# The third spare bank of the second attention goes from score blocks to blocks of the maxima, with new tables of the order of work

## The chip, the cores and the metric

One Trainium2 chip, one core of it. The metric is the time of one execution in device microseconds; three runs of the kernel before gave 1648.42, 1652.50 and 1653.64 us, median 1652.5.

## What is computed

```
h = emb[tokens] + pe                      # 16 x 512 tokens, 256 wide, float32
h = h + attn(layernorm(h))                # 16 heads x 16, over the 16 entries of the first axis, DoRA weights
h = h + ffn_attn(layernorm(h))            # 16 heads x 16, over the 512 tokens of an entry
# ffn_attn: q, k, v, out = x @ Wm + gated sum of rank-16 experts (top 2 of 8 for each batch entry) + bias
# both: softmax(q k^T) v, one exp for each score
```

## The kernel before

The program runs two stages of the same code, `attention(False, ...)` and then `attention(True, ...)` (from line 648), each over 16 items of 512 tokens. Ahead of the first lies `setup` (weights), between the two lies `gating` (the experts' gates). An item has four groups of four heads. In the first stage a group has 4 score blocks and an item 16; in the second a group has 16 and an item 64. A score block of the second stage is one product of 58 x 128 by 58 x 512 (line 713, `score_block`) into one bank of PSUM, and its exponential is one instruction of ScalarE (line 896, `exponent`). The maximum of each row, which the exponent needs subtracted, comes from a product of its own, computed two groups ahead (line 723, `max_block`) into another bank, and from one reduction of VectorE (line 962). The maxima of a group are then split into two halves on GpSimd (`split_maxima`, lines 1113 to 1116), turned on TensorE (`m`, line 789), copied by VectorE (line 971) and written by SyncE's queue into rows of `qstack` (`md`, line 1195), so that the score product itself subtracts them. In the first stage the same pair is four small products each (lines 715 and 725). A score product waits until the exponential that last read its bank is done (`exp_done`, `score_back` blocks ago), a maximum until the reduction that last read its bank is done (`max_done`, `max_back` blocks ago). The first block of a group also waits for the group's rows from DRAM (`d_read`) and for its maxima (`d_max`).

Everything else of an item is placed between the pairs: `pv` (probabilities by values, lines 778/781, into `ctxp`), `x` (turn of the context, 796), `ct0/ct1` (turn of the normalised context, 806), `o0/o1` (output projection, 853), `t0/t1` (turn of the tokens, 821), `q0 ... k1` (projections, 836), `v0/v1` (values, 853), `wq ... wo` (the item's expert weights, 865), `pl` (pooling). ScalarE has the copies that go with them: `ctxS` (904), the high part of q and k (911), `ctxT` and `hnT` (920). VectorE has the normalisation (977/981), the low parts (988), the values (997), `hout` (1008), the weights (1019) and in the first stage the layer norms (1035, 1038, 1051). GpSimd has `cs` (split of the context, 1124/1126), `vc` (values to `vp`, 1075), `rb` (bias on the residual, 1081), `uq ... uo` (experts scaled, 1089 to 1095), `wsq ... wso` (weights split, 1131/1133), `hs/xs` (1139), `nm` (1148/1150), `pg` (gather of four embedding tiles, 1104) and `pa` (positions added, 1155). SyncE's queue has `sw` and `sr` (q and k written to DRAM and read back spread, 1178 and 1190), `md` (1195), `rs` (residual load, 1205), `prep` (1211 to 1217), `ps` (store of the embedded tokens, 1221), `st` (1229) and `s2` (1233).

The order on every engine is written by hand, in strings. `FIRST` and `SECOND` hold one table for each engine: `12:k0_/1/0` puts the first half of k0 of the next item (1) behind the pair of block 12. `START` holds what comes ahead of the first item. For GpSimd and SyncE, which have no pairs, a block number only gives an order. `BANKS` says which of three further banks, T, A and B, each product of the tables uses. There are eight banks in all: two for scores, two for maxima, `ctxp`, T, A, B. `EXTRA` hands T to one of the pairs' two products in a stage, and the tables of that stage then use A and B only:

```
        self.score_bank, self.score_back = turns(4 * self.blocks, 3 if EXTRA[second] == "sc" else 2)
        self.max_bank, self.max_back = turns(4 * self.blocks, 3 if EXTRA[second] == "mx" else 2)
...
        scores = sc + [bank["T"]] if EXTRA[second] == "sc" else sc
        maxima = mx + [bank["T"]] if EXTRA[second] == "mx" else mx
```

Every engine runs its own list in order, and an instruction that waits holds all that stands behind it on that engine.

Of the kernel before, what the change touches and what calls it, by code (L numbers as in the profile page):

```python
# [64 lines left out]
FIRST = dict(
    PE="""0:pv/-1/3.0,m/0/1 2:x/-1/3 3:q1_/1/0,q1/1/0,v0_/1/0 4:v0/1/0,ct1/-1/0 5:m/0/2,o0_/-1/0,o0/-1/0,o1_/-1/0,o1/-1/0
    6:pv/0/0.0,k1_/1/0 7:x/0/0,k1/1/0 8:v1_/1/0,v1/1/0 9:pv/0/1.0,m/0/3 11:x/0/1,pv/0/2.0,t0/2/0,t1/2/0
    13:m/1/0,x/0/2,q0_/2/0 14:q0/2/0,k0_/2/0 15:pl/-1/0,k0/2/0,ct0/0/0""",
    DVE="""0:m/0/1 2:x/-1/3 3:q1/1/0 4:pns/2/0,m/0/2,v0/1/0 5:o0/-1/0,o1/-1/0,lns/-1/0 7:x/0/0,lna/-1/0,pna/2/0,k1/1/0
    9:v1/1/0,m/0/3 11:x/0/1 12:m/1/0 13:x/0/2,q0/2/0 15:k0/2/0,pl/-1/0""",  # L70
    ACT="""0:pv/-1/3.0 3:q1/1/0,ct1/-1/0 5:pv/0/0.0 7:k1/1/0 8:hs/-1/0,xs/2/0 9:pv/0/1.0 11:pv/0/2.0,t0/2/0,t1/2/0 13:q0/2/0
    15:k0/2/0,ct0/0/0""",
    POOL="""0:cs/-1/3 2:mh/0/2,vc/0/3,nm/0/0,mh/0/3 4:rb/0/0 6:hs/-1/0 8:xs/2/0,mh/1/0 9:pg/3/0 10:cs/0/0 11:cs/0/1
    12:vc/1/0,cs/0/2 14:mh/1/1,vc/1/1,vc/1/2,pa/3/0""",
    SP="""0:sr/0/3 1:md/0/1,sw/1/0 2:sr/1/0 5:rs/0/0 6:ps/2/0 7:prep/3/0 9:md/0/2 10:st/-1/0,sr/1/1 11:sw/1/1,md/0/3
    13:sr/1/2,s2/-1/0 14:md/1/0""",
)
SECOND = dict(
    PE="""1:pv/-1/3.3 3:m/0/1,q0_/1/0 5:q0/1/0 7:x/-1/3 9:pv/0/0.0 11:pv/0/0.1 12:k0_/1/0 14:k0/1/0 15:ct1/-1/0 17:pv/0/0.2
    18:pv/0/0.3 20:o0_/-1/0,m/0/2 22:o0/-1/0 23:o1_/-1/0 24:pv/0/1.0 26:o1/-1/0,wv_/1/0 28:pv/0/1.1 29:wv/1/0,k1_/1/0  # L80
    31:k1/1/0 32:q1_/1/0,q1/1/0 34:pv/0/1.2 36:x/0/0 37:pv/0/1.3 39:m/0/3 40:pv/0/2.0 42:wq_/2/0,wq/2/0,v0_/1/0 44:x/0/1
    45:v0/1/0 47:pv/0/2.1,pv/0/2.2 49:pv/0/2.3 51:wo_/0/0 52:wo/0/0,v1_/1/0 53:v1/1/0,t0/2/0 54:pv/0/3.0 56:m/1/0,t1/2/0
    57:x/0/2 59:pv/0/3.1 61:wk_/2/0,wk/2/0,ct0/0/0 63:pv/0/3.2""",
    DVE="""3:m/0/1 9:x/-1/3 12:q0/1/0 18:k0/1/0 20:m/0/2 22:o0/-1/0 26:o1/-1/0 29:wv/1/0 32:k1/1/0 36:x/0/0 39:m/0/3 40:q1/1/0
    42:wq/2/0 45:x/0/1 46:v0/1/0 52:wo/0/0 53:v1/1/0 55:m/1/0 59:x/0/2 61:wk/2/0""",
    ACT="""2:pv/-1/3.3 9:q0/1/0,pv/0/0.0 10:pv/0/0.1 12:pv/0/0.2 14:k0/1/0 16:ct1/-1/0 20:pv/0/0.3 23:pv/0/1.0 29:pv/0/1.1
    30:k1/1/0 31:pv/0/1.2 37:pv/0/1.3 38:q1/1/0,pv/0/2.0 41:pv/0/2.1 47:pv/0/2.2 50:pv/0/2.3 52:pv/0/3.0 54:t0/2/0
    56:pv/0/3.1,t1/2/0 57:pv/0/3.2 63:ct0/0/0""",
    POOL="""4:cs/-1/3 7:uv/1/0 13:mh/0/2 15:uk/2/0 21:mh/0/3 29:vc/0/3 35:uo/0/0 36:uq/2/0 38:wsv/1/0 39:wsq/2/0,cs/0/0 40:mh/1/0
    41:vc/1/0 44:vc/1/1,vc/1/2 48:cs/0/1 50:wso/0/0 52:mh/1/1 57:rb/0/0,cs/0/2 59:wsk/2/0""",  # L90
    SP="""2:sr/0/3 4:md/0/1 5:prep/2/0 13:sw/1/0,sr/1/0 19:md/0/2 27:rs/0/0 35:st/-1/0 38:md/0/3,sw/1/1 43:sr/1/1 47:md/1/0
    48:sr/1/2""",
)
START = {
    False: """-1:prep/0/0,sl/0/0,sk/0/0,pg/0/0,sk/0/1,sa/0/0,pa/0/0,ps/0/0,pns/0/0,nm/-2/0,sd/0/0,pna/0/0,xs/0/0
    -1:sb/0/0,sm/0/0,prep/1/0,sn/0/0,pg/1/0,t0/0/0,t1/0/0,sq/0/0,q0_/0/0,q0/0/0,sq/0/1,k0_/0/0,k0/0/0
    -1:sw/0/0,q1_/0/0,q1/0/0,k1_/0/0,k1/0/0,sw/0/1,sr/0/0,sr/0/1,sq/0/2,v0_/0/0,v0/0/0,v1_/0/0,v1/0/0
    -1:vc/0/0,vc/0/1,vc/0/2,sr/0/2,pa/1/0,ps/1/0,sf/0/0,sz/0/0,M/0/0.0,M/0/0.1,M/0/0.2,M/0/0.3,mh/0/0
    -1:M/0/1.0,M/0/1.1,M/0/1.2,M/0/1.3,mh/0/1,m/0/0,md/0/0,pns/1/0,nm/-1/0,pna/1/0,xs/1/0,t0/1/0,t1/1/0
    -1:q0_/1/0,q0/1/0,k0_/1/0,k0/1/0,sw/1/0,prep/2/0,pg/2/0,pa/2/0,sg/0/0,sh/0/0""",  # L100
    True: """-1:prep/0/0,gm/0/0,g/0/0,t0/0/0,t1/0/0,uq/0/0,uk/0/0,uv/0/0,wq_/0/0,wq/0/0,wk_/0/0,wk/0/0,wsq/0/0
    -1:wsk/0/0,q0_/0/0,q0/0/0,k0_/0/0,k0/0/0,sw/0/0,q1_/0/0,q1/0/0,k1_/0/0,k1/0/0,sw/0/1,sr/0/0,sr/0/1
    -1:prep/1/0,wv_/0/0,wv/0/0,wsv/0/0,v0_/0/0,v0/0/0,v1_/0/0,v1/0/0,vc/0/0,vc/0/1,vc/0/2,sr/0/2,uq/1/0
    -1:uk/1/0,gz/0/0,M/0/0.0,M/0/0.1,M/0/0.2,M/0/0.3,M/0/0.4,M/0/0.5,M/0/0.6,M/0/0.7,M/0/0.8,M/0/0.9
    -1:M/0/0.10,M/0/0.11,M/0/0.12,M/0/0.13,M/0/0.14,M/0/0.15,mh/0/0,M/0/1.0,M/0/1.1,M/0/1.2,M/0/1.3,t0/1/0
    -1:M/0/1.4,M/0/1.5,M/0/1.6,M/0/1.7,t1/1/0,m/0/0,md/0/0,M/0/1.8,M/0/1.9,M/0/1.10,M/0/1.11,wq_/1/0,wq/1/0
    -1:M/0/1.12,M/0/1.13,M/0/1.14,M/0/1.15,mh/0/1,wk_/1/0,wk/1/0,wsq/1/0,wsk/1/0""",
}


# [1191 lines left out]
```

How the kernel before makes its waits and increments, by code:

```python
            def mask_rows(m, value, _):  # L365
                for i, stack in enumerate((qstack, kstack)):
                    sp.wait_ge(s_mask, i + 1)
                    if i:
                        sp.wait_ge(s_fill, 2)
                    for b in (0, HALF):
                        sp.dma_start(stack[b:b + NMASK].rearrange("r g j t -> r (g j) t"),
                                     mask_r[:, i, :].unsqueeze(1).to_broadcast([NMASK, GROUPS * GH // 2, TOK])).then_inc(s_rows, 16)
# [9 lines left out]
            def fill(m, value, i):  # L382
                nc.gpsimd.memset(kstack[HALF * i + 32:HALF * i + HALF], FAR).then_inc(s_fill, 1)
                pool.wait_ge(s_fill, i + 1)
                if i:
                    pool.wait_ge(s_w, all_loads)
# [7 lines left out]
            def link(ins):  # L394
                links[0] += 1
                ins.then_inc(s_chain, 1)
                dve.wait_ge(s_chain, links[0])
# [1 line left out]
            def constants(m, value, _):  # L399
                link(v.memset(ones[:], 1.0))
                link(v.memset(pooled[:], 0.0))
                link(v.memset(aggr[:], 1.0))
                link(v.memset(minus_half[:], -0.5))
                link(v.memset(part_sum[:, 3, 3:4], 0.0))
                link(v.memset(vp[:], 0.0))
                link(v.memset(vp[:, :, :, HD:HD + 1], 1.0))
                dve.wait_ge(s_w, all_loads)
                for i in range(2):
                    v.tensor_copy(mask_r[:, i, :], mask_f[:, i, :]).then_inc(s_mask, 1)
                link(v.tensor_copy(mean_h[:], mean_sel[:]))
```

## Time and profile before

| what | us |
| --- | --- |
| median of three runs (lowest, highest) | 1652.5 (1648.42, 1653.64) |
| the profiled execution: its time, its span | 1652.99, 1651.2 |
| granted TensorE clock over the span | 0.934 |
| busy TensorE / VectorE / ScalarE / GpSimd | 1422.7 / 1284.8 / 1106.1 / 855.8 |
| weight loads of TensorE | 658.4 |
| first pair of the second stage starts at | 738.20 |

The span is the time between the first and the last instruction, 1.8 us less than the execution's time. Busy times are sums over both stages, so the row of the busiest engine says little by itself: the two stages have to be read one by one, and in each the length of one item. A granted clock of 1 is 2.4 GHz, 0.5 is 1.2 GHz.

### The profile page before, as it was taken

Reading aid. Unit: us, or ns where it says so; the run is one execution under the profiler, and the core shown is the slowest. Engines: PE = TensorE matmul, PEld = TensorE weight load, DVE = VectorE, ACT = ScalarE, POOL = GpSimd, SP = SyncE. Lnnn points to the kernel's source line nnn. Section 1 sums busy time; section 2 is a strip of 40 time slices with the busy share of each in tenths; the row PEclk is TensorE's granted clock in tenths of the full one; section 3 lists DMA queues with packets and bytes.
Section 4 is the critical chain, followed back from the end, with each engine's and each line's share of the span. In section 5 each row is a group of like instructions: output and inputs, shape, how many; then the busy total and the mean of one; then the engine's idle time right before and its main releaser. Section 6 shows DMA issues by size and latency. Waiting matters only on the chain.

```text
span 1651.2 us, 42681 instructions
## 1 busy us (share of the span) xinstructions
PE 1422.7 (86%) x12695; PEld 658.4 (40%) x12695; DVE 1284.8 (78%) x2494; ACT 1106.1 (67%) x1749; POOL 855.8 (52%) x1726
## 2 busy tenths in 40 slices
...
GB/s 174 125 140 201 169 172 164 174 167 153 172 163 163 189 149 63 39 90 84 88 63 94 103 65 85 83 86 80 83 96 86 61 93 99 67 87 84 75 50 39
DMA packets 176823, 182.35 MB, mean 110 GB/s; under 512 B 25281, under 2 KB 168553, under 8 KB 176753
## 3 DMA queue, kind: packets, MB, share of 16 engines
...
## 4 chain that ended last, share of the span: by engine, by line
PE 46%; POOL 4%; issue 3%; DVE 2%; ACT 1%; DMA 1%; SPq 1%; POOLq 0%; DVEq 0%; ACTq 0%
PE ctxp L778 13%; PE sc L713 9%; PE mx L723 5%; PE bankT L713 3%; PE bankA L853 3%; PE bankB L853 3%; PE bankB L836 2%; PE bankA L865 2%; PE bankA L836 2%; PE bankB L796 2%; DVE mf L962 1%; PE bankA L821 1%; POOL wh_v L1133 1%; DMA qstack<-q_stack 1%; POOL uc_q L1091 1%
## 5 line engine op out<-in xcount | busy, mean ns | idle before, releaser
L962 DVE TENSOR_REDUCE mf<-mx 128x1 f32<-128x512 f32 x1024 | 662.0, 683 | 85.2 <-PE mx L723 72.9
L896 ACT ACTIVATE prob<-sc,unfit_f 128x512 f32<-128x512 f32 x688 | 453.6, 695 | 116.0 <-PE sc L713 113.7
L723 PE MATMUL mx<-kstack,qstack 56*128 56x512 f16 x1024 | 356.8, 392 | 9.3 <-DVE mf L962 4.9
L778 PE MATMUL ctxp<-prob,vp 128*32 128x512 f32 x2048 | 269.2, 604 | 0.0
L896 ACT ACTIVATE prob<-bankT,unfit_f 128x512 f32<-128x512 f32 x336 | 231.9, 690 | 27.6 <-PE bankT L713 26.2
L713 PE MATMUL sc<-qstack,kstack 58*128 58x512 f16 x688 | 245.1, 385 | 1.3 <-ACT prob L896 1.2
L896 ACT ACTIVATE prob<-sc,unfit_a 128x512 f32<-128x512 f32 x256 | 166.2, 691 | 84.4 <-PE sc L715 84.0
L964 DVE TENSOR_REDUCE mf<-mx 128x4 f32<-128x512 f32 x256 | 168.6, 680 | 55.9 <-PE mx L725 53.6
L1113 POOL TENSOR_SCALAR msmall<-mf 128x16 f32<-128x16 f32 x128 | 32.6, 255 | 328.0 <-DVE mf L962 305.6
L715 PE MATMUL sc<-qstack,kstack 58*128 58x128 f16 x1024 | 100.4, 231 | 82.4 <-issue 61.8
L1075 POOL COPY vp<-vs 128x64 f32<-128x64 f32 x512 | 94.7, 236 | 95.6 <-DVE vs L997 94.2
L904 ACT COPY ctxS<-ctxp 128x512 f32<-128x512 f32 x128 | 74.7, 583 | 95.1 <-PE ctxp L781 88.3
L713 PEld LDWEIGHTS sc<-qstack,kstack 58*128 58x128 f16 x688 | 56.5, 93 | 196.3 <-ACT prob L896 148.2
L713 PE MATMUL bankT<-qstack,kstack 58*128 58x512 f16 x336 | 128.9, 384 | 0.4 <-ACT prob L896 0.4
L715 PEld LDWEIGHTS sc<-qstack,kstack 58*128 58x128 f16 x1024 | 61.3, 99 | 137.5 <-issue 118.7
L723 PEld LDWEIGHTS mx<-kstack,qstack 56*128 56x128 f16 x1024 | 84.2, 93 | 79.1 <-DVE mf L962 69.4
L725 PE MATMUL mx<-kstack,qstack 56*128 56x128 f16 x1024 | 101.8, 232 | 5.4 <-DMA qstack<-q_stack 4.1
L853 PE MATMUL bankA<-wh_v,hnT 128*128 128x256 f16 x576 | 92.8, 313 | 9.5 <-POOL wh_v L1133 8.6
L1126 POOL TENSOR_TENSOR ctxh<-ctxn,ctxh 128x256 f16<-128x256 f32 x128 | 85.7, 669 | 19.1 <-POOL ctxh L1124 15.9
L781 PE MATMUL ctxp<-prob,vp 128*32 128x128 f32 x2048 | 80.9, 307 | 5.8 <-ACT prob L896 5.8
L1104 POOL DMA_INDIRECT emb_t<-in_emb,idx_t x64 | 63.4, 991 | 39.0 <-issue 25.6
L920 ACT COPY ctxT<-bankB 128x1024 f16<-128x1024 f16 x48 | 48.6, 1012 | 46.0 <-PE bankB L806 45.9
...
## 6 DMA issues: line engine op xcount, KB each, us to landing
kstack<-k_stack SPq DMA_DIRECT2D x256, 96.0 KB, 2.3
qstack<-q_stack SPq DMA_DIRECT2D x256, 96.0 KB, 2.3
...
res<-h_rows SPq DMA_DIRECT2D x32, 512.0 KB, 4.0
pe_t<-in_c_pe SPq DMA_DIRECT2D x16, 512.0 KB, 5.3
h_rows<-emb_t SPq DMA_DIRECT2D x16, 512.0 KB, 4.5
...
```

The source lines that it names most:

```text
L713: return mm(to[:], kstack[rows, g, jj, t * P:(t + 1) * P], qstack[rows, g, jj, :], start=True, stop=True)
L715: return mm(to[:, cols], kstack[rows, g, jj, cols], qstack[rows, g, jj, cols], start=True, stop=True)
L723: return mm(to[:], qstack[rows, g, jj, t * P:(t + 1) * P], kstack[rows, g, jj, :], start=True, stop=True)
L725: return mm(to[:, cols], qstack[rows, g, jj, cols], kstack[rows, g, jj, cols], start=True, stop=True)
L778: last = mm(ctxp[32 * j:32 * j + 32, :], vp[:, step, h, :], prob[:, at + j, :], start=(step == 0), stop=(step == ph.steps - 1))
L781: last = mm(ctxp[32 * j:32 * j + 32, cols], vp[:, i, h, :], prob[:, at + j, cols], start=True, stop=True)
L853: last = mm(bank[ph.bank_of[kind]][:, piece * D:(piece + 1) * D], src[:, kc, of_x, i * P:(i + 1) * P], Wh[a][:, kc, of_w, :], start=(kc == ...
L896: nc.scalar.activation(prob[:, at, :], scores[ph.score_bank[g * NB + k]][:], ACT.Exp, scale=unfit[fam][:, 0:1]).then_inc(s["exp_done"], 1)
L962: ins = nc.vector.tensor_reduce(to[:, j, t:t + 1], maxima[ph.max_bank[g * NB + k]][:], AX.X, ALU.max, negate=True)
L964: ins = nc.vector.tensor_reduce(to[:, j, :], maxima[ph.max_bank[g * NB + k]][:].rearrange("p (i q) -> p i q", i=NT), AX.X, ALU.max, negate ...
L1075: ins = nc.gpsimd.tensor_copy(vp[:, i, g * GH:(g + 1) * GH, 0:HD], vs[:, i, g * 64:(g + 1) * 64].rearrange("p (j e) -> p j e", j=GH))
L1126: nc.gpsimd.tensor_tensor(ctxh[:, :, low], ctxn[:, :, cols], ctxh[:, :, cols], ALU.subtract).then_inc(s["ctx_split"], 1)
```

## The change

`EXTRA` hands bank T of the second stage to the maxima, which then have three banks, and the scores two. The tables of both stages, `START` and four bank letters of the first stage and two of the second are written anew. No function changes, and no product, copy, reduction or transfer is added or removed.

```
-EXTRA = {False: None, True: 'sc'}
+EXTRA = {False: None, True: 'mx'}
...
 FIRST = dict(
...
-    SP="""0:sr/0/3 1:md/0/1,sw/1/0 2:sr/1/0 5:rs/0/0 6:ps/2/0 7:prep/3/0 9:md/0/2 10:st/-1/0,sr/1/1 11:sw/1/1,md/0/3
-    13:sr/1/2,s2/-1/0 14:md/1/0""",
+    SP="""2:sr/0/3 3:md/0/1 6:sw/1/0,sr/1/0 7:rs/0/0 9:md/0/2,sr/1/1,prep/3/0 10:sw/1/1,md/0/3 11:s2/-1/0 12:ps/2/0,sr/1/2
+    14:md/1/0,st/-1/0""",
...
 SECOND = dict(
-    PE="""1:pv/-1/3.3 3:m/0/1,q0_/1/0 5:q0/1/0 7:x/-1/3 9:pv/0/0.0 11:pv/0/0.1 12:k0_/1/0 14:k0/1/0 15:ct1/-1/0 17:pv/0/0.2
+    PE="""1:pv/-1/3.3 3:q0_/1/0,m/0/1 5:q0/1/0 7:x/-1/3 9:pv/0/0.0 11:pv/0/0.1 13:pv/0/0.2 15:k0_/1/0 17:k0/1/0,ct1/-1/0
...
 START = {
...
-    True: """-1:prep/0/0,gm/0/0,g/0/0,t0/0/0,t1/0/0,uq/0/0,uk/0/0,uv/0/0,wq_/0/0,wq/0/0,wk_/0/0,wk/0/0,wsq/0/0
+    True: """-1:gm/0/0,g/0/0,t0/0/0,uq/0/0,t1/0/0,wq_/0/0,uk/0/0,wq/0/0,wk_/0/0,wk/0/0,q0_/0/0,q0/0/0,prep/0/0
```

What it moves is seen in the order of the built programs. First TensorE in the second stage, around the turn `ct1` of the context (line 806); a pair is one row of line 713 and one of 723, and `bankT` is the bank that changes hands. Before:

```order
L806 MATMUL bankA<-identh,ctxh 128x128 x8
L713 MATMUL sc1<-qstack,kstack 128x512
L723 MATMUL mx0<-kstack,qstack 128x512
L713 MATMUL bankT<-qstack,kstack 128x512
L723 MATMUL mx1<-kstack,qstack 128x512
L778 MATMUL ctxp<-prob,vp 32x512 x4
```

and in the change:

```order
L806 MATMUL bankA<-identh,ctxh 128x128 x8
L713 MATMUL sc0<-qstack,kstack 128x512
L723 MATMUL bankT<-kstack,qstack 128x512
L713 MATMUL sc1<-qstack,kstack 128x512
L723 MATMUL mx0<-kstack,qstack 128x512
L778 MATMUL ctxp<-prob,vp 32x512 x4
```

The scores take turns on two banks instead of three, the maxima on three instead of two; between the table's rows stand at most three pairs, before and now.

Next the queue of SyncE in the first stage, from the residual load on; `qstack<-mrow` are the rows of the maxima (`md/0/2` behind `res`), `h_rows<-emb_t` is the store `ps`. Before:

```order
L1205 DMA res<-h_rows 128x1024
L1221 DMA h_rows<-emb_t 128x1024
L1216 DMA idx_t<-in_tokens 128x4
L1217 DMA pe_t<-in_c_pe 128x1024
L1195 DMA qstack<-mrow 2x8x128 x2
L1229 DMA h_rows<-hout 128x4x256
```

and in the change:

```order
L1205 DMA res<-h_rows 128x1024
L1195 DMA qstack<-mrow 2x8x128 x2
L1190 DMA kstack<-k_stack 48x2x512 x2
L1190 DMA qstack<-q_stack 48x2x512 x2
L1216 DMA idx_t<-in_tokens 128x4
L1217 DMA pe_t<-in_c_pe 128x1024
L1178 DMA q_stack<-part_q 128x2x512
L1178 DMA q_stack<-part_q 128x512
L1178 DMA k_stack<-part_k 128x2x512
L1178 DMA k_stack<-part_k 128x512
L1233 DMA xn_rows<-hnewh 128x4x512
L1221 DMA h_rows<-emb_t 128x1024
```

The maxima's rows have moved up to the residual load; the store of the embedded tokens has moved down, behind the writes of `sw/1/1`, one more `md` and the store `s2` (`xn_rows`). (The `md/0/3` between the writes and `xn_rows` has the same row as the one shown and is left out.)

Last GpSimd in the first stage, where the embedding tiles are gathered (line 1104) and the context is split (1124, 1126):

```order
+L1075 COPY vp<-vs 128x4x16 x4
 L1104 DMA emb_t<-in_emb,idx_t 128x256 x4
-L1124 CAST ctxh<-ctxn 128x4x64
-L1126 TENSOR_TENSOR ctxh<-ctxn,ctxh 128x4x64
...
+L1075 COPY vp<-vs 128x4x16 x8
+L1113 TENSOR_SCALAR msmall<-mf 128x16
+L1114 TENSOR_SCALAR mh<-mf 128x16
+L1116 TENSOR_TENSOR mh<-msmall,mh 128x16
 L1155 TENSOR_TENSOR emb_t<-emb_t,pe_t 128x1024
+L1124 CAST ctxh<-ctxn 128x4x64
+L1126 TENSOR_TENSOR ctxh<-ctxn,ctxh 128x4x64
```

The gather moved behind two splits of the context and a copy of values; the third split moved behind the addition of the positions (1155).

## Rows read from the trace of the kernel before

**Rows 1.** Windows: start and end, length; busy time (instructions) by engine; clock, DMA share, GB/s.
```profile
276.24:313.72 37.48, 29.46 (x388) 19.15 (x388) 27.27 (x63) 20.54 (x30) 24.76 (x48) 0.91 0.54 169
712.60:738.20 25.60, 20.70 (x60) 5.84 (x61) 21.57 (x34) 2.02 (x2) 7.18 (x24) 0.53 0.19 55
1024.03:1080.90 56.87, 56.31 (x408) 20.76 (x404) 50.87 (x88) 47.44 (x77) 27.55 (x63) 1.00 0.27 84
```
**Rows 2.** Timeline of TensorE in the second stage: start, us, line, tile, [idle before <-releaser].
```profile
1054.78 0.39 PE L713 MATMUL bankT<-qstack,kstack 58*128 58x512 f16 x1
...
1055.01 0.38 PE L713 MATMUL sc<-qstack,kstack 58*128 58x512 f16 x1
1055.48 0.39 PE L723 MATMUL mx<-kstack,qstack 56*128 56x512 f16 x1
...
1059.23 0.81 PE L853 MATMUL bankA<-wh_v,hnT 128*128 128x256 f16 x6 [0.47 <-POOL wh_v L1133]
```
**Rows 3.** Waits from 700 to 1640: engine, line, waited for: total us, times, longest.
```profile
PEld sc L713 <- ACT prob L896: 148.2, 257, 0.8
...
PEld mx L723 <- DVE mf L962: 69.4, 205, 1.3
```
**Rows 4.** ScalarE by line and form, 1024.03 to 1080.90: count | busy, mean ns | idle before.
```profile
L904 ACT COPY ctxS<-ctxp 128x512 f32<-128x512 f32 x4 | 2.3, 581 | 0.4 <-PE ctxp L778 0.4
L920 ACT COPY hnT<-bankA 128x1024 f16<-128x1024 f16 x2 | 2.0, 1016 | 0.0
L911 ACT ACTIVATE part_q<-bankA,bias_fq 128x512 f16<-128x512 f32 x2 | 1.4, 688 | 0.0
```
**Rows 5.** First stage: tile res, 250 to 600 (min/median/max ns, first to last start).
```profile
L1081 POOL TENSOR_TENSOR res<-res,bias_ao x9: 2483/2486/2488, 276.3 to 575.8; 128x1024 f32<-128x1024 f32 x9
```
**Rows 6.** Timeline of TensorE and of SyncE's queue, one item of the first stage.
```profile
315.82 0.28 PE L715 MATMUL sc<-qstack,kstack 58*128 58x128 f16 x1 [4.50 <-issue]
...
308.85 0.37 SPq L1205 DMA_DIRECT2D res<-h_rows  x1
309.55 0.38 SPq L1221 DMA_DIRECT2D h_rows<-emb_t  x1
...
312.08 1.11 SPq L1195 DMA_DIRECT2D qstack<-mrow  x2
```
**Rows 7.** Timeline of ScalarE, VectorE and GpSimd in the same item.
```profile
303.80 1.01 ACT L920 COPY ctxT<-bankB 128x1024 f16<-128x1024 f16 x1 [1.67 <-PE bankB L806]
...
317.57 0.74 DVE L988 SCALAR_TENSOR_TENSOR part_k<-bankB,bias_ak,part_k 128x512 f16<-128x512 f32 x1
318.23 0.68 DVE L964 TENSOR_REDUCE mf<-mx 128x4 f32<-128x512 f32 x1
...
325.50 1.10 POOL L1104 DMA_INDIRECT emb_t<-in_emb,idx_t  x1 [0.89 <-issue]
...
329.41 0.95 POOL L1104 DMA_INDIRECT emb_t<-in_emb,idx_t  x1 [0.30 <-issue]
```
**Rows 8.** GpSimd by line, 276.24 to 313.72: the other steps of the loop.
```profile
L1075 POOL COPY vp<-vs 128x64 f32<-128x64 f32 x16 | 3.0, 235 | 0.0
L1126 POOL TENSOR_TENSOR ctxh<-ctxn,ctxh 128x256 f16<-128x256 f32 x4 | 2.7, 668 | 0.7 <-POOL ctxh L1124 0.7
L1155 POOL TENSOR_TENSOR emb_t<-emb_t,pe_t 128x1024 f32<-128x1024 f32 x1 | 2.3, 2345 | 0.0
L1124 POOL CAST ctxh<-ctxn 128x256 f16<-128x256 f32 x4 | 1.6, 396 | 0.0
L1113 POOL TENSOR_SCALAR msmall<-mf 128x16 f32<-128x16 f32 x4 | 1.0, 257 | 1.2 <-DVE mf L964 1.2
```
**Rows 9.** The page's DMA issues: count, KB each, us from issue to landing.
```profile
h_rows<-emb_t SPq DMA_DIRECT2D x16, 512.0 KB, 4.5
```
**Rows 10.** Between the stages: GpSimd's start of uv, and TensorE's first projection.
```profile
692.84 0.19 POOL L1089 COPY coef_v<-coef 128x1 f32<-128x1 f32 x1
...
697.20 2.72 PE L836 MATMUL bankA<-hnT,wh_q 128*128 128x512 f16 x6 [2.72 <-POOL wh_q L1133]
```

More of the change, by code:

```diff
@@ L65 @@
 FIRST = dict(
[L66 to L74, printed above, removed]
-    SP="""0:sr/0/3 1:md/0/1,sw/1/0 2:sr/1/0 5:rs/0/0 6:ps/2/0 7:prep/3/0 9:md/0/2 10:st/-1/0,sr/1/1 11:sw/1/1,md/0/3
-    13:sr/1/2,s2/-1/0 14:md/1/0""",
+    PE="""0:pv/-1/3.0,m/0/1 1:x/-1/3 2:q1_/1/0,q1/1/0 4:v0_/1/0,ct1/-1/0,v0/1/0 5:m/0/2,o0_/-1/0,o0/-1/0,o1_/-1/0,o1/-1/0
@@ new lines @@
+    6:pv/0/0.0,k1_/1/0 7:x/0/0 8:k1/1/0 9:m/0/3,pv/0/1.0,v1_/1/0 10:v1/1/0 11:x/0/1,pv/0/2.0,t0/2/0,m/1/0 12:t1/2/0
+    13:x/0/2,q0_/2/0,k0_/2/0,k0/2/0 14:q0/2/0 15:pl/-1/0,ct0/0/0""",
+    DVE="""0:m/0/1 1:x/-1/3 2:pns/2/0 3:q1/1/0 4:m/0/2,v0/1/0,o0/-1/0 5:o1/-1/0,lns/-1/0 7:x/0/0,lna/-1/0 8:pna/2/0,k1/1/0
+    9:m/0/3,v1/1/0 11:x/0/1,m/1/0 13:x/0/2,k0/2/0 14:pl/-1/0 15:q0/2/0""",
+    ACT="""0:pv/-1/3.0 2:q1/1/0 3:ct1/-1/0 6:pv/0/0.0 7:k1/1/0 8:hs/-1/0 9:xs/2/0,pv/0/1.0 11:pv/0/2.0,t0/2/0,t1/2/0
@@ L80 @@
[L80 to L89, printed above, removed]
```

45 lines of the change are left out of this document (29 added, 16 removed).

## The prediction

> **What bounds the kernel now.** I read the windows first, one row for an item of each stage [rows 1]. In the second stage an item takes 56.87 us and TensorE reads busy for 56.31 of them at a granted clock of 1.00 (2.4 GHz); VectorE has 50.87, ScalarE 47.44. In the first stage an item takes 37.48 us by that row and (575.8 - 276.3) / 8 = 37.44 by the residual's row [rows 5], with no engine above 29.46; there the limit is a chain of waits.
>
> Then TensorE's timeline in the second stage [rows 2]. A pair of products normally follows the pair before it after 1055.01 - 1054.78 = 0.23 us, and its two products start together. In the pair that starts at 1055.01 the maximum starts 0.47 late, at 1055.48: with two banks it must wait for VectorE's reduction two blocks ago. In this item 16 of the 64 pairs have such a late start, and the delays add up to 2.40 us (the row shown is the longest). The scores, with three banks, have none. One more wait stands in the item, 0.47 for the weights `wh_v` split by GpSimd. So TensorE stands for 2.87 of 56.87 us, though it reads busy for nearly all. The waits view says the same of the weight loads: they waited for VectorE 69.4 us in 205 places, and for ScalarE far more often, 148.2 us in 257 places [rows 3], yet without a late start behind it, since TensorE then still had work.
>
> In the first stage the timeline shows one stop of TensorE per item, 4.50 us ahead of the third group's first pair [rows 6]. That pair needs the rows of the maxima, `md/0/2`, issued at 312.08, behind the residual (308.85), the store `ps` (309.55) and `prep`. TensorE goes on at 315.82, 3.7 us after the issue.
>
> **The change part by part.** The sum is made against the profiled execution, 1652.99 us, which is 0.03% above the median of 1652.5. What a measurement can tell from no change is some 0.3%, 5 us.
>
> Second stage, maxima. A third bank gives each maximum one more reduction of time, about what the late starts are short of: they average 2.40 / 16 = 0.15 us, the longest is 0.47, and a reduction takes some 0.68 (the first stage's has the same input, [rows 7]). I take the 2.40 as gone, and the 0.47 for `wh_v` too, since `wsv` now stands well behind its product `wv` in GpSimd's list and the values behind that. That leaves 54.0 us of an item.
>
> Second stage, scores. These lose their third bank, so each waits for an exponential one block later. The trace shows no score with two banks. Below it may cost nothing (the tables set a row behind every one to three pairs, so that exponentials can keep up), above it may cost what the maxima pay now, 2.40, or more (a rival, below). ScalarE is idle for 56.87 - 47.44 = 9.4 us of an item, VectorE for 6.0, so I scale: 2.40 x 6.0 / 9.4 = 1.5 us. That gives 55.5 and a gain of 1.37 us an item. In the last item half of the blocks have no maximum, as it has no next item, so I count 15.5 items: 1.37 x 15.5 = **-21 us**, with bounds of -44 (no new wait) and 0 (as many as are taken away). The table cuts the stream of pairs at 37 places instead of 39; I give nothing for that, as ScalarE's and VectorE's remaining work hides it, and it could be some tenths of a microsecond an item if not.
>
> First stage. Nothing in its banks for pairs changes, but its orders do. `md/0/2` now stands right behind the residual, so it could be issued at 309.55, where `ps` stands now, 312.08 - 309.55 = 2.5 us sooner [rows 6]. If that pair alone set the item, that would be 2.5 us an item. But `ps` moves the other way, behind the four writes of `sw/1/1`, `md/0/3` and `s2`; the gather of the next embedding, which overwrites the tile, waits until it has landed; and in GpSimd's list the split of the context that `ct1` needs comes behind that gather. This closes a loop of one item's length, added up from the rows of before:
>
> - from `ctxT`'s copy (303.80) over output projection, layer norm and the low part of k1 (317.57 + 0.74 = 318.31): 14.5 us, and one reduction (0.68) more ahead of it: 15.2 [rows 7];
> - SyncE's queue: four writes at the rate of `md`'s two (1.11) some 2.0, `md/0/3` 1.1, `s2` and `ps` some 0.7, `ps` to its landing 4.5: 8.3 [rows 6, 9];
> - GpSimd: four gathers from 325.50 to 329.41 + 0.95, that is 4.9; two copies of values 2 x 0.75; a split of the maxima, some 0.9 (three instructions of a quarter of a microsecond and a gap); positions 2.3; two splits of the context at 0.67 + 0.40 + 0.18: in all 12.1 [rows 7, 8];
> - `ct1` on TensorE, which I take at 0.7, an estimate between nothing and the 1.01 that its copy takes [rows 7].
>
> That is 36.3; VectorE's second norm may run beside GpSimd's `hs`, for which I add 0.3. An item takes 36.6 instead of 37.44, a gain of 0.85 us, in the 13 items that gather for a later one: **-11 us**. The bounds: if the loop has slack and the pair's wait sets the item, 2.5 us plus about 1 us that TensorE now spends at a low clock (the granted clock of the item is 0.91, [rows 1]), so 3.6 x 13 = -47; if the loop is 1 us an item longer than I add up (a landing beside other transfers, instructions that take longer beside others), it is +12.
>
> Between the stages. GpSimd's `uv` (four instructions from 692.84 to 695.21, of which the first is shown) moves behind `wsq` and `wsk`, and TensorE waited 2.72 us for `wh_q` there [rows 10]: 2.4 us, between 0 and 2.72. The 32 maxima ahead of the first score have three banks now; VectorE is idle for 25.60 - 21.57 = 4.0 us in that stretch [rows 1], and I take half of it, 2.1 us, between 0 and 4.0. Together **-4.5 us**, with a bound at 0.
>
> Sum: 1653.0 - 21 - 11 - 4.5 = 1616.5, rounded to **1616 us**.
>
> **The rivals.**
>
> 1. *The wait only changes sides.* Two score banks cost all of the 2.40, and only `wh_v`'s 0.47 is gained: -7 instead of -21, **1630 us**. For it: TensorE's score loads already wait for ScalarE in 257 places [rows 3]. Against it: ScalarE's 3.4 us lower load. Chance 0.14.
> 2. *The first stage becomes longer.* The loop takes 38.4: +12 in place of -11, the rest as forecast, **1639 us**. For it: the sum is only 1.1 us under the item of now, and three of its pieces are transfers or GpSimd instructions that stretch under load. Chance 0.09.
> 3. *The first stage gains whole.* The loop has slack, as some of its pieces overlap: -47, **1580 us**. For it: the 4.50 us stop is the only long one of TensorE. Chance 0.09.
> 4. *Slower: ScalarE's copies stop the scores.* An item has twelve copies on ScalarE, 4 x 0.58 `ctxS`, 4 x 1.01 `hnT` and `ctxT`, 4 x 0.69 parts of q and k, 9.1 us in all (two of the four 1.01 and two of the four parts are shown, [rows 4]). While one runs, no exponential does, and with two banks at most two scores can be ahead. If each copy holds the next score in full, 9.1 us are lost in an item. The gains are 2.87 x 15.5 + 15.5 = 60 us, so this decides from 60 / 15.5 = 3.87 us an item. Midway between that and 9.1 is 6.5: (6.5 - 3.87) x 15.5 = +41, **1694 us**; at the full 9.1 it is 1734. Against it: a copy of 1.01 hides behind any `pv` row that TensorE has ready. Chance 0.11.
> 5. *VectorE is what counts.* TensorE's weight loads are busy for only 20.76 of 56.87 us; if TensorE's busy time is mere pipelining, then without waits for maxima the item falls to VectorE's 50.87, 6.0 x 15.5 = -93, and with the 15.5 of the rest this gives **1544 us**. The Trainium skill (Perfetto Trace Analysis, "Identifying the Most-Contended Engine") says that matmul busy share is no good measure of how near TensorE is to its limit and that the busy share of weight loads should be used; by that rule the time would be this one. Here the trace speaks against it by the starts: pairs follow at 0.23 us with nothing between them [rows 2], and only 2.87 us of an item are waits. Chance 0.02.
> 6. *Nothing that can be measured.* The first stage's loop takes 37.4 again and the scores cost 2.87: **1652 us**, give or take 5. Chance 0.05.
>
> **How the numbers follow.** The forecast itself (1616, with its own range of 1600 to 1630) has 0.50; the rivals have 0.14, 0.09, 0.09, 0.11, 0.02 and 0.05, in all 1.00. Faster by over 0.3%: 0.50 + 0.14 + 0.09 + 0.09 + 0.02 = 0.84. Within 0.3%: 0.05. Slower: 0.11. The range leaves out rivals 4, 5 and 6, 0.18, and reaches from rival 3 to some way past rival 2: 1580 to 1645.
>
> **What would show it.** In the profile after, an item of the second stage should take about 55.5 us, with maxima that start with their scores and some late scores instead, behind ScalarE's copies. A period of 57 or more, with TensorE idle for `prob`, would be rival 4. No wait for `wh_v` should be left. In the first stage the residual's row should have a period of about 36.6, the stop ahead of the third group's first pair should be some 3 us long or less, and GpSimd's gather should wait for the landing of `ps`; if it never waits there, the loop was not the limit. The first pair of the second stage should start some 15 us earlier than 738.20, 11 of them from the first stage. The forecast is wrong if the first stage's item lies above 37.5 or the second's above 56.5.

## The result, and the profile after

The changed kernel takes 1684.2 us in the median of four runs (1663.96 to 1688.93), against 1651.55 before; the ratio is 1.0154, with a 95% interval of 1.0121 to 1.0188. It is slower, by 20 to 31 us by that interval and 33 between the medians; the forecast was 1616 us, and the range ended at 1645. The profiled execution took 1683.13 us with a span of 1681.3. All ratios here go by the executions that count as fast, which leaves out 1688.93 and, in `e1_first` below, one of 4849 us. The execution of 1663.96 us had a granted clock of 0.929 over its span, the other three 0.909 to 0.910; it has no trace, so how its items differ from the ones below is not shown.

Where the time went is read from the first pair of each item in TensorE's timeline, in us of the two profiled executions:

| stretch | before | after | difference |
| --- | --- | --- | --- |
| to the first pair of the first attention | 73.7 | 68.6 | -5.1 |
| its first 15 items | 547.8 | 590.2 | +42.4 |
| its 16th item, gates, first pair of the second attention | 116.7 | 114.1 | -2.6 |
| the second attention's first 15 items | 851.8 | 840.3 | -11.5 |
| its 16th item, to the last pair | 45.3 | 51.1 | +5.8 |
| to the end | 15.9 | 17.1 | +1.2 |

The loss lies in the first attention, whose banks for scores and maxima the change does not touch. The windows of one item of each stage, and of the last item, in the columns of [rows 1]:

```profile
383.50:424.45 40.95, 32.99 (x391) 20.57 (x388) 29.02 (x63) 20.76 (x31) 24.94 (x47) 0.83 0.50 155
...
1222.80:1279.05 56.25, 55.77 (x410) 22.01 (x407) 50.19 (x90) 47.88 (x77) 27.56 (x62) 1.00 0.27 85
1613.20:1664.20 51.00, 44.93 (x284) 13.44 (x280) 25.42 (x47) 42.02 (x69) 13.25 (x28) 0.93 0.10 30
```

In the first stage an item takes 40.95 us instead of 37.48, again with no engine near it. In the second it takes 56.25 (56.27 from item to item) instead of 56.87.

The loop that the prediction added up can be walked in the timeline after, from one copy of `ctxT` to the next (ScalarE, VectorE, SyncE's queue, GpSimd, TensorE, ScalarE):

```profile
394.92 1.01 ACT L920 COPY ctxT<-bankB 128x1024 f16<-128x1024 f16 x1 [1.09 <-PE bankB L806]
...
408.04 3.17 DVE L1051 TENSOR_SCALAR xn<-emb_t,aggr,root 128x256 f32<-128x256 f32 x4
411.13 0.74 DVE L988 SCALAR_TENSOR_TENSOR part_k<-bankB,bias_ak,part_k 128x512 f16<-128x512 f32 x1
...
412.11 0.90 SPq L1178 DMA_DIRECT2D q_stack<-part_q  x2
...
414.21 1.09 SPq L1195 DMA_DIRECT2D qstack<-mrow  x2
415.60 0.41 SPq L1233 DMA_DIRECT2D xn_rows<-hnewh  x1
416.29 0.34 SPq L1221 DMA_DIRECT2D h_rows<-emb_t  x1
...
421.09 1.10 POOL L1104 DMA_INDIRECT emb_t<-in_emb,idx_t  x1 [2.07 <-DMA h_rows<-emb_t]
...
424.99 0.95 POOL L1104 DMA_INDIRECT emb_t<-in_emb,idx_t  x1 [0.30 <-issue]
...
428.33 0.29 PE L789 MATMUL bankT<-identh,mh 128*32 128x128 f16 x1 [2.42 <-POOL mh L1116]
...
429.30 2.35 POOL L1155 TENSOR_TENSOR emb_t<-emb_t,pe_t 128x1024 f32<-128x1024 f32 x1 [1.02 <-DMA emb_t<-in_emb,idx_t]
...
430.68 2.74 PE L836 MATMUL bankT<-hnT,wh_q 128*128 128x512 f16 x6
...
433.44 0.67 POOL L1126 TENSOR_TENSOR ctxh<-ctxn,ctxh 128x256 f16<-128x256 f32 x1 [0.18 <-POOL ctxh L1124]
...
434.32 1.08 PE L853 MATMUL bankA<-wh_v,hnT 128*128 128x256 f16 x6
435.24 0.61 PE L806 MATMUL bankB<-identh,ctxh 128*128 128x128 f16 x8
...
435.88 1.01 ACT L920 COPY ctxT<-bankB 128x1024 f16<-128x1024 f16 x1 [1.08 <-PE bankB L806]
```

From 394.92 to 435.88 it is 40.96 us, the item. Up to the splits each step begins when the one before it ends, or a fraction of a microsecond later. The reader sees the wait that closes it in the line of 421.09: the gather stood 2.07 us for the landing of `ps` (`h_rows<-emb_t`), which SyncE had issued at 416.29, behind the writes of `sw` and `s2`. Up to the end of the second split the order of steps is the one that the prediction gave; the lengths are:

| piece | forecast | measured |
| --- | --- | --- |
| `ctxT`'s copy to the end of k1's low part | 15.2 | 411.13 + 0.74 - 394.92 = 16.95 |
| from there to the first gather | 8.3 | 421.09 - 411.87 = 9.2 |
| gather to the end of the second split | 12.1 | 433.44 + 0.67 - 421.09 = 13.0 |
| `ct1` on TensorE, to the copy | 0.7 | 435.88 - 434.11 = 1.8 |
| sum | 36.3 | 40.95 |

The last wait on GpSimd, of the positions for the gather's own landing, is 1.02, and the norm `xn` took 3.17 us.

The last leg is not the one that the prediction had. The second split ends at 434.11, but `ct1` starts only at 435.24, as TensorE was late with what stands ahead of it in the table, a half of v0 (434.32) last. TensorE had stood 2.42 us for a split of the maxima (of the next item's second group, `mh/1/1`) that GpSimd has behind the gather and the copies of values (428.33), and its way from there to `ct1`, 6.9 us, lies in a stretch with a granted clock of 0.51, so nearly all of it at 1.2 GHz:

```profile
428.00:434.90 6.90, 6.57 (x46) 3.44 (x47) 4.77 (x15) 2.64 (x4) 4.64 (x6) 0.51 0.35 117
```

The projection q1 took 2.74 us in it and takes 1.47 at a granted clock of 1.00 (`e4_k1_first`, below). From the gather to the next copy of `ctxT` the ten items from 190 to 600 us take 14.66 to 14.87 us, whether GpSimd's splits are done after 12.74 or after 13.31: this leg goes by TensorE. In the item ahead of these, with a clock of 0.70 in that stretch, it takes 13.55, and `ct1` follows the split by 0.15. So about 1 us of the 3.5 that an item lost goes with the low clock behind TensorE's stop (an estimate, 1.13 - 0.15).

In the second attention the late maxima are gone but for a small constant. Two pairs of TensorE:

```profile
1233.56 0.39 PE L713 MATMUL sc<-qstack,kstack 58*128 58x512 f16 x1
1233.56 0.39 PE L723 MATMUL mx<-kstack,qstack 56*128 56x512 f16 x1
1233.90 0.39 PE L713 MATMUL sc<-qstack,kstack 58*128 58x512 f16 x1
1233.98 0.38 PE L723 MATMUL bankT<-kstack,qstack 56*128 56x512 f16 x1
...
1272.56 0.39 PE L713 MATMUL sc<-qstack,kstack 58*128 58x512 f16 x1 [0.32 <-ACT prob L896]
```

and the weight loads of the second of them, with what they waited for:

```profile
1233.89 0.09 PEld L713 LDWEIGHTS sc<-qstack,kstack 58*128 58x128 f16 x1 [0.24 <-ACT prob L896]
1233.97 0.09 PEld L723 LDWEIGHTS bankT<-kstack,qstack 56*128 56x128 f16 x1
```

The score at 1233.90 comes 0.34 after the pair before it instead of 0.23: its bank was not read yet. Its maximum follows 0.08 later, with its load right behind the score's. The longest late score of this item is at 1272.56. Added up over one item: late scores 1.37 us (none before), late maxima 1.16 (2.46 before). The waits view shows the shift on the side of the maxima. Their weight loads, in the columns of [rows 3], from the stage's first pair on, before (740 to 1640) and after (773 to 1690):

```profile
PEld mx L723 <- DVE mf L962: 52.4, 180, 0.9
...
PEld mx L723 <- DVE mf L962: 1.2, 3, 0.6
```

The loads of the scores waited for ScalarE before in the row of [rows 3] and in a second one, for the scores in bank T, and after in one alone:

```profile
PEld bankT L713 <- ACT prob L896: 91.3, 139, 0.8
...
PEld sc L713 <- ACT prob L896: 257.4, 467, 1.7
```

That is 148.2 + 91.3 = 239.5 us before and 257.4 after, hardly more; the prediction's 148.2 is only a part of the whole.

### The profile page after: what moved, and what is told of

It reads as the page before. It is cut to its first block, busy times and chain, and to the rows that moved or that the text cites. A ratio compares the mean times of both kernels' runs of the same rounds, so it can differ in the third digit from the quotient of the medians.

```text
span 1681.3 us, 42698 instructions
## 1 busy us (share of the span) xinstructions
PE 1454.3 (86%) x12695; PEld 685.0 (41%) x12695; DVE 1298.4 (77%) x2494; ACT 1116.4 (66%) x1749; POOL 859.4 (51%) x1726
## 4 chain that ended last, share of the span: by engine, by line
PE 51%; ACT 3%; DVE 2%; issue 1%; POOL 0%; ACTq 0%; POOLq 0%; DVEq 0%
PE ctxp L778 15%; PE sc L713 14%; PE bankB L853 4%; PE bankA L865 3%; PE mx L723 3%; PE bankB L836 3%; ACT prob L896 2%; PE bankB L796 2%; PE bankA L836 2%; PE bankA L853 2%; PE bankA L821 1%; PE bankT L723 1%; DVE mf L962 1%; PE bankB L789 0%; PE bankB L806 0%
## 5 line engine op out<-in xcount | busy, mean ns | idle before, releaser
L896 ACT ACTIVATE prob<-sc,unfit_f 128x512 f32<-128x512 f32 x1024 | 654.3, 689 | 145.6 <-PE sc L713 135.4
L962 DVE TENSOR_REDUCE mf<-mx 128x1 f32<-128x512 f32 x688 | 452.6, 683 | 29.1 <-PE mx L723 25.0
L713 PE MATMUL sc<-qstack,kstack 58*128 58x512 f16 x1024 | 341.5, 386 | 15.3 <-ACT prob L896 9.7
L723 PE MATMUL mx<-kstack,qstack 56*128 56x512 f16 x688 | 253.1, 392 | 1.6 <-DVE mf L962 1.6
L962 DVE TENSOR_REDUCE mf<-bankT 128x1 f32<-128x512 f32 x336 | 229.4, 683 | 11.0 <-PE bankT L723 9.0
L713 PEld LDWEIGHTS sc<-qstack,kstack 58*128 58x128 f16 x1024 | 85.2, 93 | 329.2 <-ACT prob L896 257.4
L1124 POOL CAST ctxh<-ctxn 128x256 f16<-128x256 f32 x128 | 50.9, 397 | 189.4 <-DVE ctxn L981 169.2
L723 PE MATMUL bankT<-kstack,qstack 56*128 56x512 f16 x336 | 131.8, 392 | 0.2 <-DVE mf L962 0.2
L715 PEld LDWEIGHTS sc<-qstack,kstack 58*128 58x128 f16 x1024 | 67.3, 105 | 157.1 <-issue 93.8
L725 PE MATMUL mx<-kstack,qstack 56*128 56x128 f16 x1024 | 115.2, 248 | 7.0 <-DMA qstack<-q_stack 3.8
L836 PE MATMUL bankB<-hnT,wh_k 128*128 128x512 f16 x288 | 85.1, 409 | 0.3 <-DVE part_k L988 0.3
```

Source lines behind the costliest of these rows:

```text
L713: return mm(to[:], kstack[rows, g, jj, t * P:(t + 1) * P], qstack[rows, g, jj, :], start=True, stop=True)
L715: return mm(to[:, cols], kstack[rows, g, jj, cols], qstack[rows, g, jj, cols], start=True, stop=True)
L723: return mm(to[:], qstack[rows, g, jj, t * P:(t + 1) * P], kstack[rows, g, jj, :], start=True, stop=True)
L725: return mm(to[:, cols], qstack[rows, g, jj, cols], kstack[rows, g, jj, cols], start=True, stop=True)
L836: last = mm(bank[ph.bank_of[kind]][:], Wh[a][:, kc, of_w, c * P:(c + 1) * P], hnT[:, kc, of_x, :], start=(kc == 0 and i == 0), stop=(kc == ...
L896: nc.scalar.activation(prob[:, at, :], scores[ph.score_bank[g * NB + k]][:], ACT.Exp, scale=unfit[fam][:, 0:1]).then_inc(s["exp_done"], 1)
```

## The experiments

All ratios are against the kernel before, run on the same chip, with 95% intervals.

**One stage at a time.** `e1_first` is the kernel before with `FIRST`, `BANKS[False]` and `START[False]` of the change; `e2_second` is it with `EXTRA`, `SECOND`, `BANKS[True]` and `START[True]` of the change.

> Tables, banks and START of the first attention alone as in the change; the second attention as before. Theory (the loss lies in the first attention, and the two stages add up): the first stage starts 5 us earlier but an item takes 40.9 us instead of 37.5, so +37 us: about 1688 us against 1651. Rival (the loss needs both, for instance through the chip's clock over the whole run): less than half of it, below 1670 us.

> Bank, tables and START of the second attention alone as in the change; the first attention as before. Theory (the stages add up): between the stages -2.6, 15 items -11.5, the last item +5.7, the end +1.2, so -7 us: about 1644 us, an item of 56.3 instead of 56.9. Rival (the second stage's gain comes from elsewhere, or is lost with the old first stage): 1651 us or more.

Measured: `e1_first` 1685.7 us in the median of five executions (1683.2 to 1698.6), ratio 1.0210 (1.0189 to 1.0230), an item of 40.9 us; `e2_second` 1643.5 us, ratio 0.9950 (0.9934 to 0.9967), an item of 56.3. The table above gives 1688.7 and 1644.3 (from 1651.4 before in these runs), so the stages add up within the spread: the first attention loses 34 to 37 us, the second wins some 8.

**The loop broken.** The change, with only `ps` moved:

```
-    SP="""... 9:md/0/2,sr/1/1,prep/3/0 10:sw/1/1,md/0/3 11:s2/-1/0 12:ps/2/0,sr/1/2
+    SP="""... 9:md/0/2,sr/1/1,prep/3/0,ps/2/0 10:sw/1/1,md/0/3 11:s2/-1/0 12:sr/1/2
```

> The change, with the store of the embedded tokens (ps) moved up in SyncE's list of the first attention, from behind s2 to behind prep; nothing else. Theory (a loop of one item's length runs through ps, the gather that waits for its landing, the splits of the context, ct1, the output projection, k1 and the writes of sw in front of ps): the loop is broken, the gather waits for no landing, an item falls from 40.9 to 37 us, and the time from 1683 to about 1632 (1620 to 1645). Rival (the item is long because TensorE stops at other places and loses clock): an item stays at 40 to 41, the time at 1680 to 1690.

Measured: 1641.1 us, ratio 0.9939 (0.9923 to 0.9954), 43 us faster than the change. Its residual row, as in [rows 5]:

```profile
L1081 POOL TENSOR_TENSOR res<-res,bias_ao x9: 2502/2506/2514, 271.9 to 574.0; 128x1024 f32<-128x1024 f32 x9
```

That is (574.0 - 271.9) / 8 = 37.8 us an item, 0.8 more than expected. In this kernel the gather waits for no landing any more (it starts 0.16 us after the copy before it), and what sets the 37.8 was not followed further. The place of one row in one table carries more than the whole loss.

**The same move alone, the other way.** The kernel before, with `ps` moved from behind `rs` to behind `s2`:

```
-    SP="""... 5:rs/0/0 6:ps/2/0 7:prep/3/0 9:md/0/2 10:st/-1/0,sr/1/1 11:sw/1/1,md/0/3
-    13:sr/1/2,s2/-1/0 14:md/1/0""",
+    SP="""... 5:rs/0/0 7:prep/3/0 9:md/0/2 10:st/-1/0,sr/1/1 11:sw/1/1,md/0/3
+    13:sr/1/2,s2/-1/0,ps/2/0 14:md/1/0""",
```

> The kernel before, with the store ps moved down in SyncE's list of the first attention, from behind the residual load to behind s2, as the change has it; nothing else. Theory (the loop closes by this move alone, and in GpSimd's old list, where a third split and a further split of maxima stand between gather and the end, it is longer still): an item takes 41 to 42 us, the time 1695 to 1710. Rival (the other moves of the change are needed for the loss): an item stays at 37.5 or falls, as md/0/2 is issued 0.7 us sooner; 1640 to 1652.

Measured: 1724.1 us, ratio 1.0437 (1.0417 to 1.0457), more than expected; an item takes 42.6. The gather on GpSimd:

```profile
405.43 1.11 POOL L1104 DMA_INDIRECT emb_t<-in_emb,idx_t  x1 [6.87 <-DMA h_rows<-emb_t]
```

It stands 6.87 us for the landing. The move alone is enough; in the change, with its other order on GpSimd, the item is 1.7 us shorter than here.

**The maxima's rows moved up, alone.** The kernel before, with the other half of what the change did to this queue:

```
-    SP="""... 5:rs/0/0 6:ps/2/0 7:prep/3/0 9:md/0/2 10:st/-1/0,sr/1/1 ...
+    SP="""... 5:rs/0/0 6:md/0/2,ps/2/0 7:prep/3/0 10:st/-1/0,sr/1/1 ...
```

> The kernel before, with the rows of the maxima of the third group (md/0/2) moved up in SyncE's list of the first attention, from behind ps and prep to right behind the residual load; nothing else. Theory (TensorE's 4.5 us stop sets the item of the kernel before): issued some 2.5 us sooner, an item falls from 37.5 to about 35, the time to about 1620 us. Rival (a chain through other engines sets the item, and the stop only takes up its slack): the stop gets shorter, another wait longer, the time stays within 5 us of 1651.

Measured: 1632.0 us, ratio 0.9881 (0.9867 to 0.9896). The stop of TensorE is now

```profile
410.41 0.22 PE L715 MATMUL sc<-qstack,kstack 58*128 58x128 f16 x1 [0.97 <-DVE mf L964]
...
417.11 0.23 PE L715 MATMUL sc<-qstack,kstack 58*128 58x128 f16 x1 [3.50 <-DVE mf L964]
```

instead of 4.50 [rows 6], and an item takes 35.7 us. So the stop did set the item, but only 1.8 of the 2.5 us came out; then VectorE's reductions are late instead, and TensorE stands 3.50 us two blocks later, where it had no such stop before. The move of `md/0/2` was worth 19 us by itself, and the move of `ps` beside it cost more than that.

**Two places in the loop.** `e4_k1_first` takes the second norm out of the loop, `e11_hs_behind` takes away only what the norm meets:

```
-    DVE="""... 7:x/0/0,lna/-1/0 8:pna/2/0,k1/1/0
+    DVE="""... 7:x/0/0,lna/-1/0 8:k1/1/0,pna/2/0
```

and

```
-    POOL="""... 5:hs/-1/0 8:xs/2/0,mh/1/0,cs/0/0 ...
+    POOL="""... 8:xs/2/0,hs/-1/0,mh/1/0,cs/0/0 ...
```

> The change, with the low part of k1 ahead of the second layer norm (pna) in VectorE's list of the first attention; nothing else. Theory (the loop through ps): the norm's 3.2 us leave the loop, ps is issued and lands 3 us sooner, until GpSimd's own list (hs, xs, two splits, a copy of values) is the limit of the gather; the gather's wait for the landing, 2.1 us, is gone and an item falls by 1.2 to 2 us, the time to 1657 to 1668 us. Rival (k1 is not in the loop): an item stays at 40.9, the time at 1680 to 1690.

> The change, with GpSimd's hs (low half of hnew, 2.2 us) moved behind xs in the list of the first attention; nothing else. Theory (in the change the second norm of VectorE meets hs, and the piece that meets it takes 2.2 us instead of 0.40, which lengthens the loop by 1.8 us): the norm's four pieces take 1.4 instead of 3.2 us, and an item falls by 1 to 1.8 us, less where GpSimd's list or s2, which needs hs, is the next limit; the time is 1660 to 1672. Rival (the norm is slow for another reason): it keeps its 3.2 us and the time stays at 1680 to 1690 or rises, as s2 ahead of ps waits for a later hs.

Measured: `e4_k1_first` 1648.9 us, ratio 0.9972 (0.9958 to 0.9986), an item of 37.9, 3.0 us less where 1.2 to 2 were expected; `e11_hs_behind` 1667.9 us, ratio 1.0087 (1.0063 to 1.0111), an item of 39.3, in the range expected. Walked as above, neither fall is the norm alone. In medians of the items, the gather starts 26.1 us after the copy of `ctxT` in the change, 24.7 in `e4_k1_first` and 25.8 in `e11_hs_behind`; from there to the next copy it is 14.8, 13.3 and 13.6. In `e4_k1_first` the gather comes 1.4 sooner, as the theory said, and waits for no landing any more, since GpSimd's list is the limit there (the copy of values before it ends at 439.42):

```profile
439.57 1.10 POOL L1104 DMA_INDIRECT emb_t<-in_emb,idx_t  x1 [0.16 <-issue]
...
449.15 1.47 PE L836 MATMUL bankT<-hnT,wh_q 128*128 128x512 f16 x6
...
452.72 0.61 PE L806 MATMUL bankB<-identh,ctxh 128*128 128x128 f16 x8 [0.55 <-POOL ctxh L1126]
```

The other 1.5 came out behind the gather, where TensorE now waits for the split, although the order around `ct1` is the same; no expectation had this. In `e11_hs_behind` the 1.8 of the norm come out, but `s2` has to wait for the later `hs` (issued at 406.76, `hs` ended at 406.49) and puts 1.4 back; most of the 1.6 us that its item lost are again `ct1`, so that it fell in the range is partly luck. Line 1051 by tile (min/median/max of its four pieces in ns), first in the change:

```profile
L1051 DVE TENSOR_SCALAR hnew<-hout,aggr,root x4: 394/450/2447, 404.0 to 405.1; 128x256 f32<-128x256 f32 x4
L1051 DVE TENSOR_SCALAR xn<-emb_t,aggr,root x4: 399/402/2208, 408.0 to 409.0; 128x256 f32<-128x256 f32 x4
```

with `hs` beside the last piece of `xn`, which started at 409.00:

```profile
408.84 2.22 POOL L1139 TENSOR_TENSOR hnewh<-hnew,hnewh 128x1024 f16<-128x1024 f32 x1 [1.48 <-ACT hnewh L929]
```

then with `hs` moved:

```profile
L1051 DVE TENSOR_SCALAR hnew<-hout,aggr,root x4: 394/450/2449, 395.5 to 396.6; 128x256 f32<-128x256 f32 x4
L1051 DVE TENSOR_SCALAR xn<-emb_t,aggr,root x4: 400/404/405, 399.6 to 400.5; 128x256 f32<-128x256 f32 x4
```

One piece of `xn` took 2208 ns while `hs` ran on GpSimd, and 405 at most without it; a piece of `hnew` still takes 2.4 us in both, beside `rb`.

**Bank and tables apart, in the second attention.** `e6_bank_only` is the kernel before with `EXTRA` alone changed to 'mx'; `e7_tables_sc` has the change's tables, letters and `START` of the second attention with `EXTRA` left at 'sc'. The edit of the first:

```
-EXTRA = {False: None, True: 'sc'}
+EXTRA = {False: None, True: 'mx'}
```

> The kernel before with the third bank handed from the scores to the maxima (the letters of EXTRA) and every table as it was. Theory (the order of the work is fitted to the banks, so bank and tables count only together): the maxima's late starts shrink from 2.4 to about 1.2 us an item, but scores start late by 2 to 6 us, as the old tables leave ScalarE no room; an item takes 58 to 62 us, the time is 1670 to 1730. Rival (the bank alone brings what the second stage won): an item of 56.3 us, 1643.

> The kernel before with tables, bank letters and START of the second attention as in the change, but the third bank left with the scores. Theory (the bank is worth little: what the maxima win by it, the scores lose, and the gain of the second stage is the tables'): late maxima come back, late scores go, an item takes 56.2 to 56.5 us and the time is 1640 to 1647, as with the bank moved. Rival (the bank is what gains): the maxima lose 2.4 us an item again and more, 57.5 us or above, 1660 or more.

Measured: `e6_bank_only` 1677.6 us, ratio 1.0156 (1.0139 to 1.0173), an item of 58.5: late maxima 1.51, late scores 3.19 us. `e7_tables_sc` 1724.6 us, ratio 1.0435 (1.0417 to 1.0452); my theory that the bank is worth little falls. Its window of an item and the maxima's weight loads from 740 to 1700:

```profile
1100.00:1161.37 61.37, 58.88 (x406) 20.74 (x404) 50.57 (x89) 48.36 (x77) 27.57 (x61) 1.00 0.25 77
```

```profile
PEld mx L723 <- DVE mf L962: 141.5, 272, 1.9
```

Late maxima of 7.7 us an item and no late score. Before, the loads of the maxima waited 52.4 us in 180 places from 740 on (line above). So neither the bank nor the tables win anything alone: 56.87 with the old pair, 58.5 and 61.4 with either one new, 56.27 with both.

**The gains together.** `e8_both` has `md/0/2` behind the residual load in the old first stage, and the change's second stage.

> The kernel before with md/0/2 behind the residual load in the first attention, and bank, tables and START of the second attention as in the change. Theory (the two gains lie in different stages and add up): 1632 - 8 = 1624 us, faster than either kernel. Rival (they share something): 1630 or more.

Measured: 1623.6 us, ratio 0.9816 (0.9800 to 0.9833), as added up, and faster than either kernel.

**The maximum first.** `e10_max_first` is `e8_both` with the pair's two products written in the other order (and the score's waits moved with it):

```
                     if second:
-                        score_block(g, k).then_inc(s["score_ready"], 1)
                         if both:
                             maximum(m, value, ahead, k, dm)
+                        ...
+                        score_block(g, k).then_inc(s["score_ready"], 1)
                         return
```

> The version of e8_both (1624 us), with the product of the maxima written ahead of the score product in each pair of the second attention. Theory (with two score banks a score's weight load waits for ScalarE and the maximum's load stands in line behind it, which makes the maximum 0.08 us late in 14 places of an item, 1.16 us in all): the maximum's load no longer waits, an item falls from 56.3 to about 55.2 us and the time to 1605 to 1612. Rival (the pair ends when both are loaded after the wait, in whatever order, or the scores now wait behind late maxima): no change, 1620 to 1627, or slower.

Measured: 1619.2 us, ratio 0.9802 (0.9786 to 0.9818); an item takes 55.83 us, 0.46 less than in `e8_both` and less than half of what I expected. No maximum starts behind its score any more, but scores now start behind their maxima, by 1.97 us in all, against 1.16 + 1.40 = 2.56 for both kinds in `e8_both`. The theory holds for the maxima and had left out that a waiting score then ends the pair alone, with its own load exposed:

```profile
1233.97 0.09 PEld L713 LDWEIGHTS sc<-qstack,kstack 58*128 58x128 f16 x1 [0.30 <-ACT prob L902]
```

(Line 902 of this kernel is line 896 of the others.)

The two runs' times overlap in their intervals; the item's length tells them apart.

## Why the prediction was wrong

**First stage: the step that failed.** It said "An item takes 36.6 instead of 37.44, a gain of 0.85 us". The loop behind that number was the right one, and `e3_ps_early` and `e9_ps_late` show that it sets the item; but it takes 40.95, and 40.95 - 37.48 = 3.5 us an item is the 42 us of the table. The terms of the sum that were sized wrong:

- The norm beside `hs`: 0.3 forecast, 1.8 measured (3.17 instead of 1.37, shown by `e11_hs_behind`). This could have been read from the trace before, in the same view of line 1051:

```profile
L1051 DVE TENSOR_SCALAR hnew<-hout,aggr,root x4: 395/454/2428, 312.9 to 313.9; 128x256 f32<-128x256 f32 x4
L1051 DVE TENSOR_SCALAR xn<-emb_t,aggr,root x4: 402/402/404, 316.3 to 317.2; 128x256 f32<-128x256 f32 x4
```

  `hnew` has the same shape as `xn`, and one of its pieces took 2428 ns there, beside `rb`, while all of `xn`'s took 0.4 us. I did not ask what the long one met.
- The queue from k1 to the gather: 8.3 forecast, 9.2 measured. `ps` is issued after 4.4 us instead of 3.8, for the gaps in front of the issues; it lands sooner than forecast, after 3.9 (the page's DMA issues, after) instead of 4.5; and the gather starts some 0.9 behind the landing, which the sum had left out.
- GpSimd: 12.1 forecast, 13.0 measured. I had the four gathers' issues, but the addition of the positions also waits for the gather's landing, 1.02 us.
- `ct1`: 0.7 forecast, 1.8 measured. It stands behind half of v0 in the new table, which I had read and not counted; but so it does in `e4_k1_first` and `e11_hs_behind`, where its copy starts 0.8 after the split. What it met in the change is TensorE's own way from the split of the maxima at a granted clock near 0.5, a path that the loop in the prediction did not have.

All four sums err to the same side: a loop added up from busy times has no gaps in it, and no stretch of TensorE at the low clock. The sum was only 1.1 us below the item of now, while its pieces were known to a microsecond each, so this was close to an even chance; I gave rival 2 (a longer loop) 0.09, and its price, 1 us an item, was a third of the true one. It was the case that came true, and with the price of 3.5 it lands on the slow side, which I had reserved for ScalarE's copies.

**The gain that hid behind it.** That `md/0/2` could be issued sooner was right, and worth 1.8 us of 2.5 an item when done alone (`e5_md_early`). In the change's own tables it does not show: with `ps` out of the way (`e3_ps_early`) an item still takes 37.8.

**Second stage: nearly.** Late scores were forecast at 1.5 us an item and came to 1.37. That the scaling by idle time came so near is luck as far as is shown: with the same banks and the old tables (`e6_bank_only`) they come to 3.19. The wait for `wh_v` is gone. The maxima were forecast at no late start and kept 1.16 us, since their loads stand behind those of waiting scores. An item takes 56.27, not 55.5, a gain of 0.6 us instead of 1.37: the waits for both kinds and for `wh_v` fell from 2.93 to 2.53, and the other 0.2 were not followed. The 15 items give 11.5 us, 9.0 by this and the rest at the stage's two ends, where items are shorter still; 21 were forecast. Rival 4, ScalarE's copies, did not come: its 3.87 us an item was never reached. Rival 5, VectorE as the limit, did not come either: VectorE is busy for 50.19 of 56.25.

**The rest.** Between the stages I forecast -4.5, and the stretch from the 16th item's first pair on gave -2.6. Neither is shown: over all runs this stretch takes 112.7 to 116.7 us with the old `START` of the second attention and 111.5 to 118.1 with the new one. I had not counted the new `START` of the first attention, -5.1. The last item of the second attention takes 5.8 us longer, in a stretch whose granted clock is 0.93, where it was 1.00 throughout before; with two score banks and no maxima between, its TensorE is busy for only 44.93 of 51.00 us. Over all runs the same item takes 45.3 to 48.6 with three score banks and 48.4 to 51.9 with two. Why it varies within each kind was not tried, and stays open.

**The verdict.** In the second stage the exchange of waits came as forecast, but half of the late maxima stayed, and more than half of the gain was lost with them. In the first the loop through `ps` was found and mis-sized by 4.4 us an item of 36.6, its last leg ran over TensorE and not over the splits, and the sign came out wrong.
